# An attention layer with a nine-tap fold: three band loads issued by GpSimd, squares taken by ScalarE, one addition for both sums

## The diff under test

GpSimd issues the band loads 7, 9 and 11 behind its work in the even step, on a semaphore of its own; ScalarE issues 1, 3 and 5, all behind its exponential in the odd step. ScalarE takes the squares of x1 into a second half of `x1_s`, behind its store of x1. GpSimd adds sum and squares in one addition of 512 elements per partition. That addition stands ahead of the two copies of the edges of `xn`, and the first of these is now an addition of zeros.

```diff
-        acc_sum = sb("acc_sum", [P, B, 256], F32)
-        acc_sq = sb("acc_sq", [P, B, 256], F32)
+        acc = sb("acc", [P, B, 2, 256], F32)
...
@@ TensorE, ahead of the fold
-                                pe.wait_ge(s_ra[slot // 2], 16 * JT * (it + 1))
+                                pe.wait_ge(s_ra[slot // 2], 16 * (JT - 3) * (it + 1))
+                                pe.wait_ge(s_rp[slot // 2], 16 * 3 * (it + 1))
@@ ScalarE
-                                load_bands(i, u, slice(0, 4))
+                                load_bands(i, u, slice(0, 3))
...
                                 values_hi(i, u, 2)
-                            if u % 2 == 1 and valid(i, u, -2):
-                                load_bands(i, u, slice(4, 6))
...
                                 act.dma_start(x1_d[...], x1_s[:, slot, 0]).then_inc(s_st[slot], 16)
+                                after(act, stat_done, s - 9)
+                                act.activation(x1_s[:, slot, 1]..., x1_s[:, slot, 0]..., ACT.Square).then_inc(sq_done, 1)
@@ GpSimd
+                        def load_bands(i, u):
+                            slot, it = place(i, u, -1)
+                            half = slot // 2
+                            av = a_d[half].rearrange("(j t) (q c) -> j q t c", j=JT, q=K2)
+                            for j in range(7, JT, 2):
+                                pool.dma_start(band[K2 * j:K2 * (j + 1), half, :, j:j + 3, :].rearrange("q t m c -> q t (m c)"),
+                                               av[j]).then_inc(s_rp[half], 16)
...
-                            if valid(i, u, -7):
-                                pool.tensor_tensor(sq_p, sq_p, x1_sq[:], ALU.add).then_inc(stat_done, 1)
...
                                 pool.tensor_copy(rows[:, 0, :, TILES:TILES + W], xv).then_inc(xhi_done, 1)
+                            if valid(i, u, -7):
+                                pool.wait_ge(sq_done, s - 6)
+                                after(pool, stat_done, s - 7)
+                            if u % 2 == 0 and valid(i, u, -1):
+                                slot, it = place(i, u, -1)
+                                after(pool, y_done, least(i, s - 4))
+                                pool.wait_ge(s_wa[slot // 2], 16 * (it + 1))
+                            if valid(i, u, 2):
                                 pool.wait_ge(xhi_done, s + 3)
                                 pool.tensor_tensor(rows[:, 1, ...], xv, rows[:, 0, ...], ALU.subtract).then_inc(xlo_done, 1)
+                            if valid(i, u, -7):
+                                acc_p = acc[:, bass.ds(it // IPI, 1)].rearrange("p a k c -> p (a k c)")
+                                pool.tensor_tensor(acc_p, acc_p, x1_s[:, slot]..., ALU.add).then_inc(stat_done, 1)
+                            if valid(i, u, 2):
                                 pool.wait_ge(xlo_done, s + 3)
-                                pool.tensor_tensor(x1_sq[:], x1p, x1p, ALU.mult).then_inc(sq_done, 1)
-                                pool.tensor_copy(rows[:, :, :, 0:TILES - 1], rows[:, :, :, W + 1:W + TILES]).then_inc(ends_done, 1)
+                                pool.tensor_tensor(rows[:, :, :, 0:TILES - 1], rows[:, :, :, W + 1:W + TILES], zeros[:],
+                                                   ALU.add).then_inc(ends_done, 1)
                                 pool.tensor_copy(rows[:, :, :, W + TILES + 1:XW], ...).then_inc(ends_done, 1)
-                                pool.tensor_tensor(sum_p, sum_p, x1p, ALU.add).then_inc(sq_done, 1)
+                            if u % 2 == 0 and valid(i, u, -1):
+                                load_bands(i, u)
```

More of the change, by code:

```diff
@@ L238, in build_kernel @@
             spread = sb("spread", [P, JT, TILES], F32, l0)
+            zeros = sb("zeros", [P, 2, 2, TILES - 1], F16, l0)
             carry = sb("carry", [P, 2, 2, 256], F32, l0)
@@ L331, in _ @@
                         pool.memset(carry[:], 0.0).then_inc(s_cst, 1)
-                        pool.memset(acc_sum[:], 0.0).then_inc(s_cst, 1)
-                        pool.memset(acc_sq[:], 0.0).then_inc(s_cst, 1)
+                        pool.memset(zeros[:], 0.0).then_inc(s_cst, 1)
+                        pool.memset(acc[:], 0.0).then_inc(s_cst, 1)
                         pool.memset(band[:, 0].bitcast(U32), 0).then_inc(s_cst, 1)
@@ L507, in build_kernel @@
                 x_keep = sb("x_keep", [P, XR, 4, 2, C], F32, c)
-                x1_s = sb("x1_s", [P, 4, 2, C], F32, c)
-                x1_sq = sb("x1_sq", [P, 256], F32, c)
+                x1_s = sb("x1_s", [P, 4, 2, 2, C], F32, c)
                 xf = sb("xf", [P, 2, W], F32, c)
@@ L528, in build_kernel @@
                 s_ra = [sem(f"band_loaded{k}", c) for k in range(2)]
+                s_rp = [sem(f"band_by_pool{k}", c) for k in range(2)]
                 s_st = [sem(f"x1_stored{k}", c) for k in range(4)]
@@ L806, in step @@
                                 act.wait_ge(x1_done, s - 5)
-                                act.dma_start(x1_d[bass.ds(2 * s - 12, 2)].rearrange("r w c -> w r c"), x1_s[:, slot]).then_inc(s_st[slot], 16)
+                                act.dma_start(x1_d[bass.ds(2 * s - 12, 2)].rearrange("r w c -> w r c"), x1_s[:, slot, 0]).then_inc(s_st[slot], 16)
+                                after(act, stat_done, s - 9)
+                                act.activation(x1_s[:, slot, 1].rearrange("p r c -> p (r c)"),
+                                               x1_s[:, slot, 0].rearrange("p r c -> p (r c)"), ACT.Square).then_inc(sq_done, 1)
                         run_steps(act, step)
@@ L869, in step @@
                                 after(dve, stat_done, s - 9)
-                                dve.tensor_tensor(x1_s[:, slot].rearrange("p r c -> p (r c)"), ps_m[:, 0:256],
+                                dve.tensor_tensor(x1_s[:, slot, 0].rearrange("p r c -> p (r c)"), ps_m[:, 0:256],
                                                   x_keep[:, bass.ds(it % XR, 1), slot].rearrange("p a r c -> p (a r c)"), ALU.add).then_inc(x1_done, 1)
@@ L924, in step @@
                                                    ALU.subtract).then_inc(xlo_done, 1)
-                                pool.wait_ge(xlo_done, s + 3)
[L926 to L932, removed]
-                                pool.tensor_tensor(x1_sq[:], x1p, x1p, ALU.mult).then_inc(sq_done, 1)
-                            if valid(i, u, 2):
-                                pool.tensor_copy(rows[:, :, :, 0:TILES - 1], rows[:, :, :, W + 1:W + TILES]).then_inc(ends_done, 1)
+                            if valid(i, u, -7):
+                                slot, it = place(i, u, -7)
+                                acc_p = acc[:, bass.ds(it // IPI, 1)].rearrange("p a k c -> p (a k c)")
+                                pool.tensor_tensor(acc_p, acc_p, x1_s[:, slot].rearrange("p k r c -> p (k r c)"), ALU.add).then_inc(stat_done, 1)
+                            if valid(i, u, 2):
+                                pool.wait_ge(xlo_done, s + 3)
+                                pool.tensor_tensor(rows[:, :, :, 0:TILES - 1], rows[:, :, :, W + 1:W + TILES], zeros[:],
+                                                   ALU.add).then_inc(ends_done, 1)
                                 pool.tensor_copy(rows[:, :, :, W + TILES + 1:XW], rows[:, :, :, TILES:2 * TILES - 1]).then_inc(ends_done, 1)
-                            if valid(i, u, -6):
-                                pool.tensor_tensor(sum_p, sum_p, x1p, ALU.add).then_inc(sq_done, 1)
+                            if u % 2 == 0 and valid(i, u, -1):
+                                load_bands(i, u)
                         run_steps(pool, step)
@@ L945, in build_kernel @@
         sign2 = sb("sign2", [P, 2], F32)
-        norm_params(nc, "d", B, NPIX, float(H * W), EPS_GN, [acc_sum[:, :, 0:C], acc_sum[:, :, C:2 * C]],
-                    [acc_sq[:, :, 0:C], acc_sq[:, :, C:2 * C]], ones, group, gn_scale[:], gn_bias[:],
+        norm_params(nc, "d", B, NPIX, float(H * W), EPS_GN, [acc[:, :, 0, 0:C], acc[:, :, 0, C:2 * C]],
+                    [acc[:, :, 1, 0:C], acc[:, :, 1, C:2 * C]], ones, group, gn_scale[:], gn_bias[:],
                     (gam[:], bet[:], EPS_BN, theta[:], sign2[:]))
```

## The computation

```python
# layer 0: x = x + csa(group_norm(x)),   x is 4 x 128 x 128 x 128 (batch, h, w, channels), f32
att = softmax(einsum('bhwc,oc->bhwo', x, w_qkv).reshape(B, N, HEADS, 9, 9) * scale)   # 4 heads
v   = einsum('pij,bnpj->bnpi', w_v, patches_3x3(x))            # one 128x128 matrix for each tap
out = einsum('bhnpq,bhnqd->bhnpd', att, v)                      # 9x9 attention of every pixel
y   = fold_3x3(out)                                             # nine taps added at their pixels
x   = x + einsum('bhwc,oc->bhwo', y, w_proj)
# layer 1: x = x + conv3x3(sign(batch_norm(group_norm(x))), sign(W) * mean|W|)
```

## The kernel as it stood

| | before |
|---|---|
| median of 3 runs | 3043.47 us (3041.99 to 3054.46) |
| the profiled execution's own time | 3027.19 us |
| its span | 3025.5 us |
| PE / PEld busy | 2683.5 us (89%) / 2408.9 us (80%) |
| DVE / POOL / ACT busy | 2270.3 us (75%) / 1717.0 us (57%) / 1501.4 us (50%) |
| DMA, mean | 215 GB/s |
| granted TensorE clock, mean | 0.97 |

### One profiled run, no edit

The page is one execution under the profiler, slowest core; times in us unless marked ns, Lnnn a source line. Parts: engine busy times, 40 slices in busy tenths (PEclk is TensorE's granted clock), DMA queues, the critical chain, the costliest instruction groups (busy, mean ns, idle before and its releaser), DMA issues. The chain is left out here.

```text
span 3025.5 us, 157519 instructions
## 1 busy us (share of the span) xinstructions
PE 2683.5 (89%) x64345; PEld 2408.9 (80%) x64345; DVE 2270.3 (75%) x3787; ACT 1501.4 (50%) x2220; POOL 1717.0 (57%) x2324
## 2 busy tenths in 40 slices
PE   7879999898898988988989899888889999859999
PEld 3368888887888887888888788888788888849998
DVE  8967777776777777777777677777677777738888
ACT  4445555554555555555555455555455555513332
POOL 2046776766766766666666677666667777620000
PEclk9979999999999999999999999999999999979999
DMA  6547777777777777777777778777777878738777
GB/s 248 214 136 221 226 230 222 226 216 220 214 223 219 228 222 227 203 223 213 224 215 218 206 220 226 217 217 220 207 222 218 231 223 228 223 97 223 220 220 198
DMA packets 629667, 650.76 MB, mean 215 GB/s; under 512 B 46560, under 2 KB 461220, under 8 KB 625064
## 3 DMA queue, kind: packets, MB, share of 16 engines
q1 hardware_dynamic: 483496, 569.16, 63.6%
q10 hardware_dynamic: 145664, 73.41, 9.8%
HBM read 188.34 MB, written 152.06 MB: 113 GB/s over the span
## 5 line engine op out<-in xcount | busy, mean ns | idle before, releaser
L849 DVE TENSOR_TENSOR v_s<-ps_v,v_s 128x768 f16<-128x768 f32 x768 | 734.2, 956 | 469.7 <-ACT v_s L764 457.6
L764 ACT ACTIVATE v_s<-ps_v 128x768 f16<-128x768 f32 x768 | 622.0, 810 | 864.6 <-PE ps_v L662 854.6
L696 PE MATMUL ps_y<-band,vt 117*64 117x45 f16 (+1 forms) x40960 | 885.0, 205 | 179.9 <-issue 142.4
L696 PEld LDWEIGHTS ps_y<-band,vt 117*64 117x64 f16 x40960 | 816.6, 117 | 261.9 <-issue 208.4
L662 PE MATMUL ps_v<-wv_h,xn 128*128 128x128 f16 x9216 | 929.7, 222 | 45.2 <-issue 26.4
L662 PE MATMUL ps_v<-wv_l,xn 128*128 128x128 f16 x4608 | 834.2, 222 | 9.1 <-issue 9.1
L905 POOL TENSOR_TENSOR an<-e,ri 128x648 f32<-128x648 f32 x256 | 483.4, 1888 | 618.3 <-issue 335.1
L662 PEld LDWEIGHTS ps_v<-wv_h,xn 128*128 128x128 f16 x9216 | 749.6, 99 | 86.2 <-issue 35.7
L662 PEld LDWEIGHTS ps_v<-wv_l,xn 128*128 128x128 f16 x4608 | 458.7, 100 | 29.4 <-issue 8.2
L918 POOL TENSOR_TENSOR a_s<-an,a_s 128x648 f16<-128x648 f32 x256 | 376.3, 1470 | 112.2 <-ACT a_s L797 105.6
L672 PE MATMUL ps_l<-wq_h,xn 128*128 128x324 f16 x1024 | 303.6, 309 | 30.7 <-issue 13.0
(11 more groups left out here) (199 smaller groups left out, 2937.4 us busy)
## 6 DMA issues: line engine op xcount, KB each, us to landing
vt<-v_s SPq DMA_DIRECT2D x1024, 234.0 KB
a_scratch<-a_s SPq DMA_DIRECT2D x128, 648.0 KB, 6.1
vt<-v_s SPq DMA_DIRECT2D x256, 216.0 KB
band<-a_scratch SPq DMA_DIRECT2D x896, 50.6 KB
band<-a_scratch ACTq DMA_DIRECT2D x768, 50.6 KB
xc<-in_x SPq DMA_DIRECT2D x32, 1024.0 KB, 4.8
x_in<-in_x SPq DMA_DIRECT2D x256, 128.0 KB, 4.6
x_scratch<-x_s ACTq DMA_DIRECT2D x256, 128.0 KB, 4.3
```

Source lines behind the costliest of these rows:

```text
L696: last = pe.matmul(o[:, col:col + hi - lo, r:r + 3], vt[0:KT, slot // 2, t, row, 64 * h:64 * h + 64], win[:, h, l, lo:hi, :], start=tile = ...
L764: act.activation(vp[:, :, :, 0, :], ps_v[(u + g) % 2][:, 0:768].rearrange("p (q h d) -> p q h d", q=3, d=HD), ACT.Copy).then_inc(vhi_done, 1)
L849: dve.tensor_tensor(vp[:, :, :, 1, :], ps_v[(u + g) % 2][:, 0:768].rearrange("p (q h d) -> p q h d", q=3, d=HD), vp[:, :, :, 0, :], ALU.su ...
```

## Timing with the edit

The kernel now needs 1.5% more time.

The changed kernel is slower: 3078.38 us median (3070.57 to 3090.88) against 3042.73 us for the kernel before, a ratio of 1.0149 with a 95% interval of 1.011 to 1.0187.

What follows compares the result with a forecast made beforehand. TensorE was taken to bound the layer 0 loop, losing mostly one wait ahead of the fold. From 3042.73 us, the one counted gain was 0.3 us over 128 double steps, 38 us; forecast 3010 us, range 2940 to 3085.

Steps and rivals of the forecast that it cites:

- The loop is bound by the wait for the band loads ahead of the fold: Layer 0 loop: TensorE waits ahead of the fold 70.9 us per 1000 us, 1.4 us per double step, about 180 us overall.
- The last to be issued are two loads by ScalarE, and TensorE waits for these; that gives 0.3 us in each double step, 38 us in all: ScalarE's two band loads, done at 1224.85; moving them gains 0.3 of 1.4 us per double step, 38 us over 128.
- GpSimd issues a load in 0.36 to 1 us: End of GpSimd's even step: last load out at 1224.5 at 0.36 us each, or 1226.4 at 1 us each.
- The strongest way to the other side: GpSimd issues at 1 us or more a load; 0.5 us lost per double step, 64 us, 3107 us; no separate chance.
- The wide addition takes 1.4 us and delays the edge copies, and the band wait swallows most of it: GpSimd's even step: 1.4 us ahead of the edge copies where the square took 0.61 us; most delay swallowed.
- ScalarE has room for its square: ScalarE takes over the square of x1, which took GpSimd 0.61 us; it was claimed to have room, with no cost given.
- The sums: Prediction's arithmetic: 38 us gain and 3010 us forecast; GpSimd's even step ending at 1223.5, its loads starting near 1223.4.

## Review

### Why the prediction was wrong

The forecast was 3010 us, a gain of about 1%; measured were 3078.38 us, a loss of 1.49% (1.1 to 1.87%). Two steps failed. The gain was counted from two loads by ScalarE that were taken for the last to land, and moving loads away from ScalarE gained nothing. And the addresses of the tiles, which the change moves, were put at nothing, and they are most of the loss.

**The main cause is where the tiles lie, which the prediction did not look at.** The change adds a tile `zeros` of 72 bytes per partition ahead of the tiles that the value loads, the store of x1 and the write of the attention weights read, and into which x is loaded. It so moves these from multiples of 256 bytes to 96 past one. With the same instructions and 928 unused bytes behind `zeros`, which bring them back to multiples of 256, the changed kernel took 3044.6 us, 1.0017 of before (0.9991 to 1.0042), where it had 1.0149. So about 1.3 of the 1.5% are placement (by the medians of the changed kernel alone, 3078.38 and 3044.6 us, it is 1.1%). The kernel before, with nothing but 96 unused bytes in that place, became slower by 0.83%; with 256 unused bytes it stayed the same (1.0000). A pad of 32 bytes in the changed kernel, to a multiple of 64 but 128 past one of 256, left it at 1.015.

How it comes out as time: transfers out of the moved tiles take longer (the 512-byte packets of the x1 store 32 ns for 29 ns on average), and so does SyncE's issue of a value load (937 ns for 861 ns at the median). SyncE issues almost without a pause through the double step, so its first band load is issued at 14.99 us and not at 14.11 us, and TensorE waits for the last band load ahead of the fold. The kernel before with the 96 bytes, where nothing else differs, shows the same chain: 32 ns, 927 ns, the first band load at 14.90 us, the last landing at 23.61 us where it was 22.85 us. The instructions that compute took the same time in it. By the Trainium skill, "DMA: Bandwidth & Descriptors", section "How a descriptor splits into AXI transactions", a transaction has to start at a multiple of 256 bytes, and a descriptor that starts elsewhere fetches from the boundary below, with beats that are paid and not used. This case agrees with it: offsets of 96 and of 128 bytes both cost, and 0 does not, at three different addresses. By this rule of the Trainium skill a packet of 512 bytes takes 16 beats at a multiple of 256 and, by my estimate from that rule, 19 at 96 past one; the packets' mean grew by 10%.

Point by point:

- *The loop is bound by the wait for the band loads ahead of the fold.* Right. That wait grew from 70.9 to 76.3 us in 1000 us, and fell to 64.7 us with the tiles of the changed kernel placed well. It is also where other savings go: with the wide addition put behind the edge copies, TensorE's wait for those fell from 13.0 to 0.7 us, the wait ahead of the fold rose to 86.6 us, and the kernel still took 1.0137 of before.
- *The last to be issued are two loads by ScalarE, and TensorE waits for these; that gives 0.3 us in each double step, 38 us in all.* This step failed. They are the last to be issued, but in the kernel before ScalarE's last band packet (21.66 us into the double step) was later than SyncE's (21.32 us) in only 30 of 56 double steps. With the loads alone moved to GpSimd, ScalarE's last packet ended 1.6 us earlier and SyncE's 0.26 us later, and the last landing on the two queues moved only from 22.85 to 22.77 us. SyncE's seven loads, behind ten value loads on the same queue, then come last in most double steps. The kernel took 3049.46 us, a loss of 0.48% (0.15 to 0.8%), about 15 us, where a gain of 38 us was counted.
- *GpSimd issues a load in 0.36 to 1 us.* Right: 0.57 us at the median, 1.76 us for three. The strongest way to the other side, slow issues by GpSimd at a cost of 64 us, had the sign of the result but not its cause. That 3078 us lies between 2940 and 3085 us comes from the width of this range, not from the mechanism.
- *The wide addition takes 1.4 us and delays the edge copies, and the band wait swallows most of it.* Right in both: it takes 1.27 us, and with it put behind the edge copies the ratio is 1.0137 for 1.0149, a difference well inside either interval.
- *ScalarE has room for its square.* Right. With tiles at multiples of 256, ScalarE's squares and the one wide addition without the moved loads are a gain, 0.9967 (0.9943 to 0.9991). Times the 1.0048 of the loads alone this gives 1.0015, about the 1.0017 that the whole change costs when it is placed well.
- *The sums.* 38 us off 3043 us is 3005 us; no term of the prediction gives the other 5 us up to 3010. And 1223.5 less 0.61 and 0.73 plus 1.4 is 1223.6, not 1223.4. Neither changes the outcome.

Why moving the loads to GpSimd loses half a per cent is not settled. With them alone, ScalarE's wait for GpSimd's normalisation is longer, and the wait ahead of the fold is not shorter (74.5 us for 70.9 us). The first fence is the kernel before, the second that run, both from 1000 to 2000 us:

```profile
ACT a_s L797 <- POOL an L905: 73.6, 76, 1.6
```

```profile
ACT a_s L797 <- POOL an L913: 91.4, 81, 2.9
```

The normalisation comes behind the three issues on GpSimd; that this wait is the cost was not tried. Beside it, the 576-byte packets of SyncE's band loads take 43.8 ns on average in that run and 40.9 ns in the kernel before, which was not followed up either.

### What to carry to other kernels

Where transfers are near the path that sets the end, read every added, removed or resized tile as a change of the addresses of all tiles behind it. Keep the tiles that transfers read at multiples of 256 bytes per partition, and put a small helper tile behind them. What the place of a tile that transfers write costs is open: `vt` and `band` stood 96 past a multiple of 256 in every kernel here, and moving them was not tried. Before a slowdown is blamed on the new work, put the same bytes as an unused tile into the old kernel: it separates the layout from the work in one run. And look for the load that lands last, queue by queue, before one is taken for the one that is waited for: it need not be the one that is issued last.

### What the runs showed of the hardware

- 96 unused bytes per partition ahead of the tiles cost 0.83% (0.52 to 1.14%) in a kernel whose transfers are busy three quarters of the time; 256 unused bytes cost nothing (-0.27 to 0.27%). It was not tried which tile's address does it, x1_s, v_s, a_s or x_in. The packets' means between 300 and 2600 us, without and with the 96 bytes, differ most for the 512-byte ones out of x1_s (29.0 and 32.1 ns); the 2048-byte ones out of v_s took 109.2 and 110.9 ns, the 512-byte ones into x_in 32.5 and 32.9 ns, the 5184-byte ones out of a_s 213.9 and 213.3 ns.
- GpSimd's issue of a load of 50.6 KB in 90 pieces of 576 bytes takes 0.57 us of its own time at the median. Its data packets are 1152 and 4608 bytes, where those of SyncE and ScalarE for the same kind of load are 576 bytes. The queues of the kernel after (packets, MB, share of the 16 engines' span):

```profile
q1 hardware_dynamic: 483496, 569.16, 63.8%
q10 hardware_dynamic: 107648, 53.49, 7.3%
q0 software_dynamic: 18432, 20.04, 3.1%
```

In the kernel before, ScalarE's queue q10 had 145664 packets with 73.41 MB. The three loads took 38016 packets from it and needed 18432 on GpSimd's own, in about the same time of the transfer engines: 9.8% of 16 engines' span before, 7.3 + 3.1 = 10.4% after.
